# A graph kernel on one Trainium2 core: the edge-block bounds move to GpSimd's queue, and half of the row table is zeroed, in part inside the loop

## The chip, the cores and the metric

The kernel runs on one core of one Trainium2 chip. The metric is the device time of one execution in microseconds, the median of several runs. The profile is one execution, recorded by the hardware; its span is the time from the first to the last instruction of the core.

The core has five engines, each with an instruction queue of its own: TensorE (PE, matmuls), VectorE (DVE), ScalarE (ACT), GpSimd (POOL) and SyncE (SP, which here issues most DMAs). DMAs of all queues run on the same 16 DMA engines.

## The reference, cut to what matters

Two graph layers over 50000 nodes and 50000 edges (`src`, `dst`, sorted by `dst`), 128 channels:

```
h = relu(layernorm(x))
x = x + L0(h)                      # messages h[src] * filter(edge), summed by dst, then an MLP
h = relu(layernorm(x))
neigh = h[dst] @ W_neigh.T + b_neigh
agg = segment_sum(neigh, src)      # summed by src
x = x + h @ W_self.T + b_self + agg / max(count, 1)
```

The second sum goes by `src`, which is not sorted. The kernel therefore sorts the rows `neigh` into bins by `src` through a table in device memory.

## The kernel before, in words

Nodes and edges are padded to 98 quads of 512. There are three stages, each a block that all engines enter and leave through a barrier.

**Setup.** SP loads indices, weights and constants, then writes zeros over the row table `row_dram` in device memory. That table has 196 bins (one per 256 nodes) of `BCAP` = 320 slots, each slot of 130 words (128 channels, a count, the index). The zeros go out in seven DMAs (`ZERO_DMAS`, line 395) from the tile `pads`, which DVE sets to zero; each source row of 364 words is repeated 25 times. Behind them in SP's queue stands a round trip: it waits for `starts_ready`, stores the first edge of each block (`starts`, a product of DVE at line 466) to `off_dram` (line 398), waits, loads it back as one row into `start_row` (line 400), and waits again. The row is used later as addresses of windows.

Meanwhile DVE and ACT make one-hots of the edges' bins (lines 447, 591 and 594), PE counts edges per bin and unit with them (line 567), and DVE checks that every assumption holds (`violations`, among them that no bin has more than 320 rows) and computes the bases of each bin (lines 512 to 518). At the end it writes `flag`. All engines read `flag` behind the barrier: with no violation they take the quick branch, otherwise a slow one without bins. GpSimd gathers the keys of 5 tiles (line 535) and splits four bias rows (`bf2`, `bm2`, `bself`, `bneigh`) into three bf16 parts each, for biases added by PE; the fourth is made but not used by PE.

**The loop.** A software pipeline of 98 quads over 112 steps; each engine's queue holds the stages of different quads in a fixed order. In step s: GpSimd gathers quad s of x (line 820), DVE takes its statistics (line 854), ACT its roots (lines 1098, 1104) and two steps later the normed rows (line 1108), and so on down to the scatter of quad s - 14 into the row table (line 833). In the first seven steps PE, DVE and ACT also compute the rank of each edge in its bin (lines 1222, 1223, 1001, 1126). The first steps are written out. SP's part of a step (line 90 is its counter of passed waits) loads edge weights every second step (line 728), loads x for the residual, windows and keys, and stores messages (line 744) and rows, in this order of lags: x 8, y 11, edge weights 0, windows 6, keys 11, hidden windows 12, message store 3, h1 store 10. In steps 0 to 2 only the edge weights exist. GpSimd waits for `table_zeroed` once, ahead of the scatter of quad 0 in step 14.

**The last stage** loads each bin's slots back, sums them by one-hot matmuls and writes the result.

Of the kernel before, what the change touches and what calls it, by code (L numbers as in the profile page):

```python
# [9 lines left out]
C = 128  # L10
P = 128
QT = 4
QROWS = QT * P
# [18 lines left out]
BINS = ROWS // BIN  # L32
# [3 lines left out]
RW = C + 2  # L36
TABLE2_ROWS = BINS * BCAP
ZERO_DMAS = 7
ZERO_RUN = 364
ZERO_RUNS = TABLE2_ROWS * RW // (P * ZERO_RUN * ZERO_DMAS)  # L40
GROUP = 64
GROUPS = -(-QUADS // GROUP)
ACT_UNITS = QUADS // 7
# [123 lines left out]
def gnn_kernel(nc, ins, out_dram):  # L167
# [5 lines left out]
    with ExitStack() as ctx:  # L173
        def sb(name, shape, dt=f32):
            return ctx.enter_context(nc.sbuf_tensor(name, shape, dt))
# [83 lines left out]
        half_bit = sb("half_bit", [P, TILES])  # L259
        slot0 = sb("slot0", [P, TILES])  # L260
        reach = sb("reach", [P, TILES // 2, WT])
        bias3 = sb("bias3", [P, 4, QROWS], bf16)
        ones3 = sb("ones3", [P, P], bf16)

        iota4 = sb("iota4", [P, QROWS])
# [28 lines left out]
        n2_stored = [s4(f"stored{p}") for p in range(2)]  # L294
        n2_agg, capped, rc_ready, cm_ready = s4("agg_ready"), s4("capped"), s4("rc_ready"), s4("cm_ready")
        n2_yb, n2_out = s4("yb_ready"), s4("out_ready")

        def zero_parts(table, width, n_rows):

# [6 lines left out]
        with ExitStack() as sems:  # L306
# [32 lines left out]
            too_many = sems.enter_context(nc.sbuf_tensor("too_many", [QUADS, 2, QT], f32))  # L339
            neg_key = sems.enter_context(nc.sbuf_tensor("neg_key", [P, TILES], f32))  # L340
            apart = sems.enter_context(nc.sbuf_tensor("apart", [P, TILES // CHUNKS, QUADS], f16))
            violations = sems.enter_context(nc.sbuf_tensor("violations", [P, 8], f32))
            violated = sems.enter_context(nc.sbuf_tensor("violated", [P, 1], f32))
            part = sems.enter_context(nc.sbuf_tensor("part", [P, 12, C], f32))
            partb = sems.enter_context(nc.sbuf_tensor("partb", [P, 12, C], bf16))
            columns = sems.enter_context(nc.sbuf_tensor("columns", [P, TILES], i32))
            columnf = sems.enter_context(nc.sbuf_tensor("columnf", [P, TILES], f32))
            bins = sems.enter_context(nc.sbuf_tensor("bins", [P, TILES], i32))
# [8 lines left out]
            both = sems.enter_context(nc.sbuf_tensor("both", [P, QUADS], i32))  # L357
            upper = sems.enter_context(nc.sbuf_tensor("upper", [P, QUADS], f32))
            lower_n = sems.enter_context(nc.sbuf_tensor("lower_n", [P, QUADS], f32))
            over = sems.enter_context(nc.sbuf_tensor("over", [P, 3, QUADS], f32))  # L360
            base = sems.enter_context(nc.sbuf_tensor("base", [P, GROUPS, QT, QUADS], f32))
            base_int = sems.enter_context(nc.sbuf_tensor("base_int", [P, GROUPS, QT, QUADS], i32))
            base_parts = sems.enter_context(nc.sbuf_tensor("base_parts", [P, GROUPS, QT, QUADS], i32))
# [11 lines left out]
            @block.sync  # L375
            def _(sp):
                for t, a in ((cur[:], ins["dst_flat"][0:ROWS].rearrange("(p t) -> p t", p=P)),
                             (nxt[:], ins["dst_flat"][1:ROWS + 1].rearrange("(p t) -> p t", p=P)),
                             (ends[:, 0, :], ins["tile_first"].partition_broadcast(P)),
                             (ends[:, 1, :], ins["tile_last"].partition_broadcast(P)),  # L380
                             (first_row[0:1, :], ins["tile_first"].unsqueeze(0))):
                    sp.dma_start(t, a).then_inc(dst_loaded, 16)
                sp.dma_start(consts[:], ins["consts"]).then_inc(consts_loaded, 16)
                sp.dma_start(src_nat[:], ins["src_nat"]).then_inc(src_loaded, 16)
                sp.dma_start(iota4[:], ins["iota4"]).then_inc(src_loaded, 16)
                for t, name in weights:
                    sp.dma_start(t[:], ins[name]).then_inc(weights_loaded, 16)
                for t, name in rows:
                    sp.dma_start(t[:], ins[name].partition_broadcast(P)).then_inc(weights_loaded, 16)

                sp.wait_ge(zeros_set, 1)
                sp.dma_start(msg_dram[ROWS:ROWS + SPAN, :].rearrange("(p w) c -> p (w c)", p=HALF), pads[0:HALF, 0:WT * MW]).then_inc(pads_set, 16)
                sp.dma_start(h1_dram[ROWS:ROWS + SPAN, :].rearrange("(p w) c -> p (w c)", p=HALF), pads[0:HALF, 0:WT * C]).then_inc(pads_set, 16)
                for k in range(ZERO_DMAS):
                    sp.dma_start(row_dram.rearrange("r c -> (r c)").rearrange("(k p r n) -> k p r n", k=ZERO_DMAS, p=P, n=ZERO_RUN)[k, :, :, :],
                                 pads[:, 0:ZERO_RUN].unsqueeze(1).to_broadcast([P, ZERO_RUNS, ZERO_RUN])).then_inc(table_zeroed, 16)
                sp.wait_ge(starts_ready, 1)
                sp.dma_start(off_dram.rearrange("(p g) -> p g", g=QT), starts[:, 0:QT]).then_inc(starts_out, 16)
                sp.wait_ge(starts_out, 16)
                sp.dma_start(start_row[0:1, :], off_dram.unsqueeze(0)).then_inc(starts_in, 16)  # L400
                sp.wait_ge(starts_in, 16)
                sp.wait_ge(pads_set, 16 * 2)
                sp.wait_ge(weights_loaded, 16 * (len(weights) + len(rows)))

            @block.vector
            def _(dve):
# [98 lines left out]
                link(nc.vector.tensor_scalar(upper[:], upper[:], FIELD, None, ALU.mult))  # L505
                link(nc.vector.tensor_tensor(lower_n[:], both[:], upper[:], ALU.subtract))
                nc.vector.tensor_scalar(over[:, 1, :], upper[:], float(BCAP), None, ALU.is_gt)
                link(nc.vector.tensor_scalar(over[:, 2, :], lower_n[:], float(BCAP), None, ALU.is_gt))
                link(nc.vector.tensor_reduce(out=violations[:, 5:8], in_=over[:], axis=AX.X, op=ALU.add))

                nc.vector.tensor_reduce(out=violated[:], in_=violations[:], axis=AX.X, op=ALU.add).then_inc(violated_ready, 1)
                link(nc.vector.tensor_copy(base[:, :, 0, :], psum[:, 4:4 + GROUPS, 0:QUADS]))
# [10 lines left out]
            @block.gpsimd  # L523
            def _(pool):
                done = [0]

                def link(ins_):

                    done[0] += 1
                    ins_.then_inc(pool_chain, 1)  # L530
                    pool.wait_ge(pool_chain, done[0])

                pool.wait_ge(tiles_found, 1)
                for g in range(QT + 1):
                    nc.gpsimd.indirect_dma_start(
                        out=tile_keys[:, g, :], out_offset=None, in_=ins["dst_tiles"],
                        in_offset=bass.IndirectOffsetOnAxis(ap=tile_idx[:, g:g + 1], axis=0)).then_inc(tiles_in, 16)
                pool.wait_ge(weights_loaded, 16 * (len(weights) + len(rows)))
                for k, b in enumerate((bf2, bm2, bself, bneigh)):
                    link(nc.gpsimd.tensor_copy(partb[:, 3 * k, :], b[:]))  # L540
                    link(nc.gpsimd.tensor_copy(part[:, 3 * k, :], partb[:, 3 * k, :]))
                    link(nc.gpsimd.tensor_tensor(part[:, 3 * k + 1, :], b[:], part[:, 3 * k, :], ALU.subtract))
                    link(nc.gpsimd.tensor_copy(partb[:, 3 * k + 1, :], part[:, 3 * k + 1, :]))
                    link(nc.gpsimd.tensor_copy(part[:, 3 * k + 2, :], partb[:, 3 * k + 1, :]))
                    link(nc.gpsimd.tensor_tensor(part[:, 3 * k + 2, :], part[:, 3 * k + 1, :], part[:, 3 * k + 2, :], ALU.subtract))
                    link(nc.gpsimd.tensor_copy(part[:, 3 * k + 1, :], partb[:, 3 * k + 1, :]))
                    link(nc.gpsimd.tensor_scalar(part[:, 3 * k, :], part[:, 3 * k, :], third[:, 0:1], None, ALU.mult))
                    link(nc.gpsimd.tensor_scalar(part[:, 3 * k + 1, :], part[:, 3 * k + 1, :], third[:, 1:2], None, ALU.mult))
                    link(nc.gpsimd.tensor_tensor(part[:, 3 * k, :], part[:, 3 * k, :], part[:, 3 * k + 1, :], ALU.add))
                    link(nc.gpsimd.tensor_scalar(part[:, 3 * k + 2, :], part[:, 3 * k + 2, :], third[:, 2:3], None, ALU.mult))  # L550
                    link(nc.gpsimd.tensor_tensor(part[:, 3 * k, :], part[:, 3 * k, :], part[:, 3 * k + 2, :], ALU.add))
                    nc.gpsimd.tensor_copy(bias3[:, k, :].rearrange("p (t c) -> p t c", t=QT), part[:, 3 * k, :].unsqueeze(1).broadcast_to([P, QT, C]))

            @block.tensor
            def _(pe):
# [82 lines left out]
        with nc.If(unfit == 0):  # L638
# [8 lines left out]
            with ExitStack() as sems:  # L647
# [73 lines left out]
                def _(sp):  # L721
# [68 lines left out]
                    def step(s, even, odd, pair, slot, late):  # L790
                        if there(s - 8):
                            load_x(s - 8, even)
                        if there(s - 11) and not kept(s - 11, late):
                            store_y(s - 11, odd)
                        if even == 0 and there(s):
                            load_ew(pair)
                        if there(s - 6):
                            load_windows(s - 6, even)
                        if there(s - 11):
                            load_keys(s - 11, odd)  # L800
                        if there(s - 12):
                            load_hidden(s - 12, even)
                        if there(s - 3):
                            store_msg(s - 3, odd)
                        if there(s - 10):
                            store_h1(s - 10, even)
                    over_steps(sp, step)
                    for p in range(2):
                        sp.wait_ge(h1_stored[p], 16 * (QUADS // 2))
# [1503 lines left out]
```

## Time and profile before

| | before |
|---|---|
| runs (us) | 1713.0, 1713.23, 1710.95 |
| median (us) | 1713.0 |
| span of the profiled execution (us) | 1698.8 |
| setup, to the barrier (us) | 0 to 121.3 |
| loop and last stage (us) | 122 to 1698.8 |

The profiled execution has no time of its own beside its span; 1713.0 - 1698.8 = 14.2 us is what lies around the span, by the median. The setup is 7% of the span. It is read best from the timeline and the barrier's rows (line 306), since busy shares over the whole span say little about it.

### The profile page before, as it was taken

The numbers are of one execution on the slowest core, as the hardware profiler recorded it, in microseconds if no ns is written. First come the engines' busy times: TensorE is split into PE (matmuls) and PEld (weight loads), VectorE is DVE, ScalarE is ACT, GpSimd is POOL, SyncE is SP. The second block draws the span as 40 slices with busy tenths as digits, with TensorE's granted clock in tenths as the row PEclk, the third lists the DMA queues.
The fourth block names the chain that finished last, engine by engine and source line by source line (L and its number), as shares of the span: only waits on it lengthen the run. The fifth ranks groups of instructions, "written<-read, shape, count | busy, mean of one in ns | idle before, by whom it ended". The sixth has DMA issues, their size and how long they took to land. (4 is left out here: it accounts for less than half of the span.)

```text
span 1698.8 us, 50848 instructions
## 1 busy us (share of the span) xinstructions
PE 1503.3 (88%) x14320; PEld 1171.8 (69%) x14320; DVE 1365.2 (80%) x4546; ACT 1077.7 (63%) x2460; POOL 1023.8 (60%) x943
## 2 busy tenths in 40 slices
PE   1427779999999999999999999999999975999997
PEld 0113356777777777777777777777778764888886
DVE  8926668878888888888888888888888854999996
ACT  5904568777777777777777777777777421444443
POOL 5103224766666666666666667766765354777776
PEclk9658879999999999999999999999999987999999
DMA  9981236777777777777777777777776644999997
GB/s 272 340 257 42 53 101 193 213 210 224 216 218 220 220 226 216 225 218 223 224 214 228 215 220 207 197 205 204 198 208 184 185 138 147 285 281 281 282 280 211
DMA packets 302227, 360.15 MB, mean 212 GB/s; under 512 B 41068, under 2 KB 229742, under 8 KB 302132
## 3 DMA queue, kind: packets, MB, share of 16 engines
q1 hardware_dynamic: 225140, 281.29, 56.3%
q0 software_dynamic: 25248, 52.08, 10.9%
q10 hardware_dynamic: 51744, 25.70, 5.0%
q8 instruction: 38, 0.62, 0.2%
q14 instruction: 57, 0.47, 0.1%
HBM read 206.74 MB, written 152.17 MB: 211 GB/s over the span
## 5 line engine op out<-in xcount | busy, mean ns | idle before, releaser
L820 POOL DMA_INDIRECT xg<-in_x,srcs x392 | 405.6, 1035 | 406.7 <-issue 268.2
L833 POOL DMA_INDIRECT row_table<-row_out,posq x392 | 384.9, 982 | 165.1 <-issue 115.5
L1405 PE MATMUL psum<-bin_rows,bin_hot 64*128 64x129 f32 x3920 | 247.3, 278 | 37.3 <-DVE bin_hot L1377 36.2
L1405 PEld LDWEIGHTS psum<-bin_rows,bin_hot 64*128 64x128 f32 x3920 | 229.0, 189 | 55.6 <-DVE bin_hot L1377 41.7
L1215 PE MATMUL psum<-hotT,hwin 64*128 64x128 f32 x2352 | 160.9, 284 | 5.6 <-issue 4.2
L1108 ACT ACTIVATE xn<-xg,shift,roots 128x128 f32<-128x128 f32 x392 | 161.2, 492 | 6.6 <-DVE shift L892 6.3
L1203 PE MATMUL psum<-hot,win 64*128 64x128 f32 x2352 | 159.0, 282 | 6.3 <-DVE hot L922 6.3
L1114 ACT ACTIVATE nhT<-psum 128x512 f32<-128x512 f32 x98 | 58.5, 597 | 167.0 <-PE psum L1187 159.4
L1215 PEld LDWEIGHTS psum<-hotT,hwin 64*128 64x128 f32 x2352 | 142.2, 191 | 17.9 <-issue 7.3
L1203 PEld LDWEIGHTS psum<-hot,win 64*128 64x128 f32 x2352 | 140.2, 189 | 18.4 <-issue 6.5
L1377 DVE TENSOR_TENSOR bin_hot<-iota,bin_rel 128x1280 f32<-128x1280 f32 x98 | 146.2, 1492 | 4.5 <-DVE bin_rel L1374 0.2
L1181 PEld LDWEIGHTS psum<-wneigh,comb 128*128 128x128 f32 x784 | 95.7, 192 | 74.8 <-issue 72.0
L1194 PE MATMUL psum<-basis,wf 50*128 50x512 f32 x196 | 115.3, 670 | 14.9 <-DVE su L899 14.7
L1421 ACT ACTIVATE x<-psum,inverse 128x128 f32<-128x128 f32 x200 | 57.0, 367 | 103.1 <-DVE inverse L1387 103.1
L1181 PE MATMUL psum<-wneigh,comb 128*128 128x128 f32 x784 | 114.2, 289 | 4.5 <-ACT comb L1114 3.0
L1181 PE MATMUL psum<-wf,su 128*128 128x128 f32 x784 | 115.4, 291 | 0.0
L1181 PE MATMUL psum<-wm,nsu 128*128 128x128 f32 x784 | 113.6, 288 | 0.0
L1266 PE MATMUL psum<-aggs,wm 128*128 128x512 f32 x196 | 111.0, 648 | 2.2 <-ACT aggs L1114 2.2
L932 DVE TENSOR_SCALAR h1s<-x,mvs,roots 128x128 f32<-128x128 f32 x392 | 112.3, 365 | 0.6
L1181 PEld LDWEIGHTS psum<-wf,su 128*128 128x128 f32 x784 | 96.5, 194 | 22.6 <-issue 22.6
L1181 PEld LDWEIGHTS psum<-wm,nsu 128*128 128x128 f32 x784 | 94.9, 191 | 22.2 <-issue 22.2
L1181 PE MATMUL psum<-wlin,hT 128*128 128x128 f32 x784 | 106.9, 281 | 0.5 <-ACT hT L1114 0.4
(183 smaller groups left out, 3216.7 us busy)
## 6 DMA issues: line engine op xcount, KB each, us to landing
win<-msg_table SPq DMA_DIRECT2D x392, 96.8 KB
hwin<-h_table SPq DMA_DIRECT2D x392, 96.0 KB
row_table<-pads SPq DMA_DIRECT2D x7, 4550.0 KB, 36.5
bin_rows<-row_table SPq DMA_DIRECT2D x98, 325.0 KB, 4.1
msg_table<-msgw SPq DMA_DIRECT2D x98, 258.0 KB
nx<-in_x_nodes SPq DMA_DIRECT2D x98, 256.0 KB
h_table<-h1s SPq DMA_DIRECT2D x98, 256.0 KB
y_table<-ys SPq DMA_DIRECT2D x61, 256.0 KB
```

The costliest lines, as they stand in the source:

```text
L820: nc.gpsimd.indirect_dma_start(out=xg[:, par, t, :], out_offset=None, in_=ins["x"], in_offset=bass.IndirectOffsetOnAxis(ap=srcs[:, par, t: ...
L833: nc.gpsimd.indirect_dma_start(out=row_dram, out_offset=bass.IndirectOffsetOnAxis(ap=posq[:, par, t:t + 1], axis=0), in_=row_out[:, par, t ...
L932: last = nc.vector.tensor_scalar(h1s[:, par, t, :], x1[:, par, t, :], mv_[:, t, 0:1], nrstd[:, t:t + 1], ALU.subtract, ALU.mult)
L1108: last = nc.scalar.activation(out[:, t, :], source[:, t, :], ACT.Relu, bias=shift_[:, t:t + 1], scale=rstd_[:, t:t + 1])
L1114: nc.scalar.activation(out, ps, func).then_inc(done, 1)
L1181: last = nc.tensor.matmul(ps[:, t * P:(t + 1) * P], left[:, t * P:(t + 1) * P], weights_[:], start=(b is None), stop=(b is None or t == QT ...
L1194: nc.tensor.matmul(u_ps[:], wf1[at:at + BASIS, :], basis[at:at + BASIS, slot, :], start=True, stop=True).then_inc(e_u, 1)
L1203: last = nc.tensor.matmul(tile_ps(agg_at, 2 * g + h), win[half_of(h), par, g, w, 0:C], hot[half_of(h), par, g, w, :], start=(w == 0), stop ...
L1215: last = nc.tensor.matmul(tile_ps(rows_at, 2 * g + h), hwin[half_of(h), par, g, w, :], hotT[half_of(h), par, g, w, :], start=(w == 0), sto ...
L1266: nc.tensor.matmul(nu_ps[:], wm1[:], aggs[:], start=True, stop=True).then_inc(n_u, 1)
L1377: nc.vector.tensor_tensor(bin_hot[:, par, :, :], iota4[:, 0:BIN].unsqueeze(1).broadcast_to([P, BT, BIN]), bin_rel[:].unsqueeze(2).broadcas ...
L1405: last = nc.tensor.matmul(bank[2 * slot + b][:, h * MW:(h + 1) * MW], bin_hot[half_at(b), slot % 2, w, h * P:(h + 1) * P], bin_rows[half_a ...
```

## The change

Four edits:

- SP's round trip of the block starts goes to GpSimd's queue, behind its bias chains.
- The first 160 slots (`BMIN`) of a bin are no longer zeroed, only slots 160 to 319. A zero DMA covers 28 bins, reads 64 of the 128 partitions of `pads` (the lower and the upper half in turn) and writes runs of 325 words. Four of the seven go out in the setup, three at the ends of SP's steps 1, 2 and 3 of the loop.
- DVE checks that both bins of every column have at least 160 rows (two more comparisons, and reductions over 5 and 10 columns in place of 3 and 8).
- GpSimd makes three bias chains, without `bneigh`; `part`, `partb` and `bias3` shrink.

```diff
-ZERO_RUN = 364
-ZERO_RUNS = TABLE2_ROWS * RW // (P * ZERO_RUN * ZERO_DMAS)
+ZERO_EARLY = 4
+ZERO_BINS = BINS // ZERO_DMAS
+BMIN = BCAP // 2
+ZERO_RUN = (BCAP - BMIN) * RW // HALF_P
...
+        def zero_rows(sp, k):
+
+            piece = row_dram[k * ZERO_BINS * BCAP:(k + 1) * ZERO_BINS * BCAP, :].rearrange("(b s) c -> b s c", s=BCAP)
+            part = slice(HALF_P * (k % 2), HALF_P * (k % 2) + HALF_P)
+            sp.dma_start(piece.rearrange("b s c -> b (s c)")[:, BMIN * RW:BCAP * RW].rearrange("b (p n) -> p b n", p=HALF_P),
+                         pads[part, 0:ZERO_RUN].unsqueeze(1).to_broadcast([HALF_P, ZERO_BINS, ZERO_RUN])).then_inc(table_zeroed, 16)
...
-                for k in range(ZERO_DMAS):
-                    sp.dma_start(row_dram.rearrange("r c -> (r c)").rearrange("(k p r n) -> k p r n", k=ZERO_DMAS, p=P, n=ZERO_RUN)[k, :, :, :],
-                                 pads[:, 0:ZERO_RUN].unsqueeze(1).to_broadcast([P, ZERO_RUNS, ZERO_RUN])).then_inc(table_zeroed, 16)
-                sp.wait_ge(starts_ready, 1)
-                sp.dma_start(off_dram.rearrange("(p g) -> p g", g=QT), starts[:, 0:QT]).then_inc(starts_out, 16)
-                sp.wait_ge(starts_out, 16)
-                sp.dma_start(start_row[0:1, :], off_dram.unsqueeze(0)).then_inc(starts_in, 16)
-                sp.wait_ge(starts_in, 16)
+                for k in range(ZERO_EARLY):
+                    zero_rows(sp, k)
...
-                link(nc.vector.tensor_scalar(over[:, 2, :], lower_n[:], float(BCAP), None, ALU.is_gt))
-                link(nc.vector.tensor_reduce(out=violations[:, 5:8], in_=over[:], axis=AX.X, op=ALU.add))
+                nc.vector.tensor_scalar(over[:, 2, :], lower_n[:], float(BCAP), None, ALU.is_gt)
+                nc.vector.tensor_scalar(over[:, 3, :], upper[:], float(BMIN), None, ALU.is_lt)
+                link(nc.vector.tensor_scalar(over[:, 4, :], lower_n[:], float(BMIN), None, ALU.is_lt))
+                link(nc.vector.tensor_reduce(out=violations[:, 5:10], in_=over[:], axis=AX.X, op=ALU.add))
...
-                for k, b in enumerate((bf2, bm2, bself, bneigh)):
+                for k, b in enumerate((bf2, bm2, bself)):
...
+                pool.wait_ge(starts_ready, 1)
+                pool.dma_start(off_dram.rearrange("(p g) -> p g", g=QT), starts[:, 0:QT]).then_inc(starts_out, 16)
+                pool.wait_ge(starts_out, 16)
+                pool.dma_start(start_row[0:1, :], off_dram.unsqueeze(0)).then_inc(starts_in, 16)
+                pool.wait_ge(starts_in, 16)
...
+                        if at_first(s, ZERO_DMAS - ZERO_EARLY + 1) and s >= 1:
+                            zero_rows(sp, ZERO_EARLY + s - 1)
```

## Rows read from the trace of the kernel before

**Rows 1.** The head of the profile's page.

```profile
span 1698.8 us, 50848 instructions
```

**Rows 2.** Busy time by window: window, length, PE, PEld, DVE, ACT, POOL, PE clock, DMA share, GB/s.

```profile
0.00:122.00 122.00, 31.46 (x110) 13.58 (x110) 84.20 (x300) 62.26 (x176) 29.54 (x61) 0.75 0.96 300
...
250.00:1410.00 1160.00, 1125.13 (x9849) 878.33 (x9846) 957.32 (x3592) 832.80 (x1673) 752.59 (x745) 0.99 0.72 208
```

**Rows 3.** Timeline, 93 to 125 us, SP's queue (SPq): start, duration, engine, line, what.

```profile
82.52 14.38 SPq L395 DMA_DIRECT2D row_table<-pads  x1
...
96.95 12.84 SPq L398 DMA_DIRECT2D block_starts<-starts  x1
...
119.75 0.23 SPq L400 DMA_DIRECT2D start_row<-block_starts  x1
...
122.00 1.19 SPq L728 DMA_DIRECT2D ew<-in_ew_pairs  x2
```

**Rows 4.** Line 306, the setup's barrier: ns min/median/max, first and last start in us.

```profile
L306 DVEq DRAIN  x1: 661/661/661, 96.9 to 96.9; - x1
...
L306 SPq DRAIN  x1: 7/7/7, 121.2 to 121.2; - x1
...
L306 DVEq EVENT_SEMAPHORE  x1: 21/21/21, 121.3 to 121.3; - x1
```

**Rows 5.** Line 395, the issues of zeros: ns min/median/max, first and last start.

```profile
L395 SPq DMA_DIRECT2D row_table<-pads x7: 603/13452/14382, 17.5 to 82.5; - x7
```

**Rows 6.** Busy time by window, a stretch in which only zeros run.

```profile
104.00:110.00 6.00, 0.00 (x0) 0.00 (x0) 0.00 (x0) 0.00 (x0) 0.00 (x0) 0.50 1.06 344
```

**Rows 7.** Timeline of DVE in the setup: the block starts and the last checks.

```profile
59.09 0.17 DVE L466 CAST starts<-startf 98x5 int32<-98x5 f32 x1
...
92.69 0.21 DVE L508 TENSOR_SCALAR over<-lower_n 128x98 f32<-128x98 f32 x1
92.94 0.46 DVE L509 TENSOR_REDUCE violations<-over 128x3 f32<-128x294 f32 x1
```

**Rows 8.** Tile tile_keys: GpSimd's issues, their landing; last, the fourth's landing alone.

```profile
L535 POOL DMA_INDIRECT tile_keys<-in_dst_tiles,tile_idx x5: 945/1071/1112, 14.6 to 20.1; - x5
...
DMA to landing us min/median/max: 4.2/6.6/8.2
...
DMA to landing us min/median/max: 7.7/7.7/7.7
```

**Rows 9.** Timeline of POOL: the chain of bneigh, first and last of 13.

```profile
42.06 0.29 POOL L540 CAST partb<-bneigh 128x128 bf16<-128x128 f32 x1
...
48.34 0.61 POOL L552 CAST bias<-part 128x512 bf16<-128x512 f32 x1
```

**Rows 10.** Line 447, DVE's one-hots, from 42 to 49 and 49 to 56.4 us.

```profile
L447 DVE TENSOR_SCALAR shared<-iota_h,columnf,packed_one x25: 297/370/759, 41.4 to 48.9; 128x98 f16<-128x98 f16 x25
...
L447 DVE TENSOR_SCALAR shared<-iota_h,columnf,packed_one x35: 293/296/302, 48.9 to 56.2; 128x98 f16<-128x98 f16 x35
```

**Rows 11.** Timeline, step 0: first and fourth gather of x, DVE's statistics.

```profile
124.36 1.04 POOL L820 DMA_INDIRECT xg<-in_x,srcs  x1 [75.40 <-DVE srcs L850]
...
128.21 0.94 POOL L820 DMA_INDIRECT xg<-in_x,srcs  x1 [0.30 <-issue]
...
131.14 0.87 DVE L854 BATCH_NORM_STATS2 stats<-xg 128x6 f32<-128x128 f32 x4
```

**Rows 12.** Timeline, steps 1 to 4: what the loop's later zeros would meet.

```profile
143.40 0.86 DVE L854 BATCH_NORM_STATS2 stats<-xg 128x6 f32<-128x128 f32 x4
...
164.70 0.94 POOL L820 DMA_INDIRECT xg<-in_x,srcs  x1 [0.30 <-issue]
165.24 1.11 SPq L728 DMA_DIRECT2D ew<-in_ew_pairs  x2
173.86 0.86 DVE L854 BATCH_NORM_STATS2 stats<-xg 128x6 f32<-128x128 f32 x4
180.97 0.71 ACT L1074 ACTIVATE junk<-ew,cols 128x512 f32<-128x512 f32 x1
```

More of the change, by code:

```diff
@@ L261, in gnn_kernel @@
         reach = sb("reach", [P, TILES // 2, WT])
-        bias3 = sb("bias3", [P, 4, QROWS], bf16)
+        bias3 = sb("bias3", [P, 3, QROWS], bf16)
         ones3 = sb("ones3", [P, P], bf16)
@@ L341, in gnn_kernel @@
             apart = sems.enter_context(nc.sbuf_tensor("apart", [P, TILES // CHUNKS, QUADS], f16))
-            violations = sems.enter_context(nc.sbuf_tensor("violations", [P, 8], f32))
+            violations = sems.enter_context(nc.sbuf_tensor("violations", [P, 10], f32))
             violated = sems.enter_context(nc.sbuf_tensor("violated", [P, 1], f32))
-            part = sems.enter_context(nc.sbuf_tensor("part", [P, 12, C], f32))
-            partb = sems.enter_context(nc.sbuf_tensor("partb", [P, 12, C], bf16))
+            part = sems.enter_context(nc.sbuf_tensor("part", [P, 9, C], f32))
+            partb = sems.enter_context(nc.sbuf_tensor("partb", [P, 9, C], bf16))
             columns = sems.enter_context(nc.sbuf_tensor("columns", [P, TILES], i32))
@@ L359, in gnn_kernel @@
             lower_n = sems.enter_context(nc.sbuf_tensor("lower_n", [P, QUADS], f32))
-            over = sems.enter_context(nc.sbuf_tensor("over", [P, 3, QUADS], f32))
+            over = sems.enter_context(nc.sbuf_tensor("over", [P, 5, QUADS], f32))
             base = sems.enter_context(nc.sbuf_tensor("base", [P, GROUPS, QT, QUADS], f32))
```

## The prediction, made before the changed kernel was run

> **What bounds the kernel now.** The profile shows a span of 1698.8 us [rows 1]; the runs shown have a median of 1713.0 us, so 14.2 us lie around the span. The profile has no other time of its own execution, so I make the sum on the span and take its result off 1713.0. I first cut the span into stages with the view of busy time in windows [rows 2]. In the long middle stage (250 to 1410 us) PE is busy for 1125 of 1160 us, and the change touches nothing there. In the setup stage (0 to 122 us) no compute engine is busy for more than 84 of 122 us, yet the DMA share is 0.96. This is a stage with one late transfer rather than a busy engine.
>
> Which one, the timeline around its end shows [rows 3]. SP issues the last piece of zeros at 82.52 and is held in that issue for 14.38 us. Only then does it come to the store of the block starts at 96.95 (held 12.84 us), whose data land behind all zeros; the reload goes out at 119.75 and the loop's first load at 122.00. The rows of the barrier say the same [rows 4]: DVE, the last compute engine, has drained at 96.9 + 0.66 = 97.55, SP drains at 121.2, and all pass at 121.3. The setup waits 23.7 us for SP alone, and SP for its own queue.
>
> Why SP is held: seven pieces of 28 bins x 320 slots x 130 words x 4 bytes = 4.66 MB each; the first issue takes 0.6 us, the median 13.45 us, because the queue behind it is full [rows 5]. While nothing but zeros runs, they move at 344 GB/s [rows 6], so one old piece needs 13.5 us.
>
> **The change, part by part.**
> *Pieces of zeros.* A piece now has 28 bins x 160 slots x 130 words x 4 = 2.33 MB, half of the old one. At the rate of [rows 6] it takes 6.8 us. Four of them from 17.5 us on [rows 5] are done about 27 us later, near 47 us, and SP reaches the barrier before that. Even at half that rate (13.5 us each) they end near 74 us, still ahead of DVE.
>
> *Bounds through GpSimd.* The block starts are written by DVE at 59.09 [rows 7]. GpSimd then issues a store, waits for it, issues the reload and waits again. The trace has no plain store from this queue; the nearest rows are its five gathers of tile keys, issued in 0.95 to 1.11 us and landed 4.2 to 8.2 us after issue, with zeros in flight [rows 8]. Two of the slowest end at 59.3 + 2 x 8.2 = 75.7 us. Below them, zero cost is the other end. Both lie under DVE's 97.55, so this costs nothing; DVE's chain is the cover. Behind GpSimd's new waits nothing is queued but the barrier.
>
> *One bias chain fewer.* The chain of bneigh runs on GpSimd from 42.06 to 48.95 [rows 9]. It looks like free work, but DVE's packed one-hots beside it show otherwise [rows 10]: 25 start between 41.4 and 48.9 us (one every 0.31 us, the longest 759 ns), while in the stretch right behind, with GpSimd idle, 35 start in 7.3 us (one every 0.215 us, none over 302 ns). In 6.9 us DVE gets 22 done; at the quick pace it needs 2.1 us less. DVE is the last engine, PE's counts wait for its last one-hots, so I count all of it: -2.1 us.
>
> *New checks.* Two more comparisons of 128x98, at most 0.21 us each [rows 7], overlapped to about 0.12, and a reduction over 490 elements in place of 294: 0.46 us grows by some 0.2. Together +0.45 us on DVE's chain.
>
> *The barrier.* DVE becomes last: 97.55 - 2.1 + 0.45 = 95.9, and passing 0.1 us later gives 96.0 in place of 121.3 [rows 4]. That is **-25.3 us**. What follows the barrier (branch, first loads) keeps its own time.
>
> *Three pieces in the loop.* SP issues them at the ends of steps 1, 2 and 3. Steps 0 and 1 are nearly empty on SP, so the first piece follows the very first two loads of edge weights (issued from 122.00 on old time [rows 3]): it goes out at about 123.2 and fills the DMA engines until about 132. The second follows the next edge weights a few us later, until about 139. The issue itself costs SP 0.6 us with an empty queue [rows 5]. Who is hurt: GpSimd's first gather of x. Its fourth transfer is issued at 128.21 and DVE takes the rows at 131.14 with no idle before [rows 11], so an undisturbed one lands in 2.9 us or less. With zeros in flight the five gathers of tile keys needed 4.2 to 8.2 us, and the fourth of them, issued when the zeros had begun, 7.7 us [rows 8]. I take 7.7, since here too four gathers of the same queue follow each other under zeros: 128.21 + 7.7 = 135.9, **+4.8 us**. DVE's queue is in order: behind that wait stand the next ranks, and PE's ranks and ACT's roots wait for these, so it is paid in full, once. Its ends are 0 (it lands in time after all) and 8.2 - 2.9 = 5.3 us at the full rate of zeros.
>
> The second gather has more room: DVE comes to it at 143.40 [rows 12], and its last issue is 5 us behind the first gather's, so 133.2 + 8.2 = 141.4 is in time. The third piece goes out behind the first message store, at about 165.2, and is done by 172 to 179. It meets the last gather issued at 164.70: 164.70 + 8.2 = 172.9, needed at 173.86; and the edge weights issued at 165.24 are needed by ACT only at 180.97 [rows 12]. So these cost nothing, with 1 us to spare in each at the worst.
>
> **Sum:** -25.3 + 4.8 = -20.5 us. Span 1678.3, time 1713.0 - 20.5 = **1692.5 us**.
>
> **The rivals.**
> *A. The gather is not delayed.* For it: 5.3 us is worked out from gathers of other rows, whose queue may have suffered from weights loading too. Against it: the landing times climb, from 4.2 for the first to 7.7 for the fourth and 8.2 for the last, as the zeros fill the engines [rows 8]. Then the whole -25.3 stays: 1687.7 us.
>
> *B. A piece of zeros from 64 partitions moves slower than one from 128.* Each new piece reads half of pads; the old ones read all 128 partitions, and no row shows the rate from 64. By bounds: at half of 344 GB/s a piece takes 13.5 us, so every packet of zeros that a gather waits behind takes up to twice as long. The gathers of tile keys landed 14.6 + 4.2 = 18.8 to 20.1 + 8.2 = 28.3 us, four steps of 2.4 us each [rows 8]. At twice that, 4.8 us, the fourth gather of x (the first is issued at 124.36 [rows 11]) lands at 124.4 + 4.2 + 3 x 4.8 = 143.0, 11.9 us late in place of 4.8: 1713.0 - 25.3 + 11.9 = 1699.6 us. A rate in between gives about 1696. The Trainium skill has a rule that speaks for this rival ("SBUF — State Buffer", "Door 1: The DMA port swizzle"): the lower or upper 64 partitions reach only 8 of the 16 ports, and two transfers on the two halves don't make up for it. By its limit of about 218 GB/s, which is an estimate here, a piece would take 10.7 us; no row here shows it.
>
> *C. GpSimd's round trip becomes the last.* If its store had to wait until DVE is at its last checks, at 92.69 [rows 7], two transfers of 8.2 us each end at 109.1, the barrier opens 13.1 us later than I say, and the time is 1692.5 + 13.1 = 1705.6. Against it: the tile keys' issues stood beside the same one-hots and took at most 1.11 us, little over the shortest, 0.95 [rows 8]. The Trainium skill's warning on this ("SBUF — State Buffer", "SBUF: two separate sides", the trap that DVE blocks DMA) is that such DVE work keeps GpSimd from writing descriptors; the issues in this trace show next to nothing of it.
>
> *D. Slower than before: the strided zeros crawl.* The new pieces write 1300 bytes, then jump by a whole bin of 166 KB. If that, with 64 partitions, took a piece over 20 us, the four early ones would reach past the barrier (17.5 + 4 x 20 = 97.5), the loop's first loads would stand behind them in SP's queue, and each further us on a piece costs 4 us. From 26 us a piece (90 GB/s, about a quarter of [rows 6]) the gain is gone; at 30 us the time is about 1713 - 25.3 + 40 = 1728 us. Nothing in the profile points to so low a rate: the seven old pieces hold 344 GB/s with packets of 1456 bytes.
>
> That the change doesn't do what it says would mean that the count check sends the kernel to its other branch. By the reference's indices, with the padding, the 196 bins hold 216 to 300 rows each, all over 160 and under 320, so I give that nothing.
>
> **How the numbers follow.** Forecast 0.52 (1689.5 to 1695), A 0.13, B 0.25, C 0.04, D 0.06 with all that I haven't seen. The range runs from A (1687.7, less the 2 us by which the lowest of the shown runs lies under their median) to B's far end with 1 us for rooms that close: 1686 to 1701. C and D lie over it. A measurement of this kernel can tell about 0.2% (3.4 us) from no change. Forecast, A, B and C are all faster by more than that: 0.94; D holds the rest, 0.02 for no change that shows and 0.04 for slower.
>
> **What would show it.** The barrier passes near 96.0 us with DVE's drain as the last; the one-hots between 42 and 49 us stand 0.215 us apart; GpSimd's two transfers are done by 76. In the loop DVE waits for the gather of x once, some 5 us, right after the first ranks, and not in steps 2 to 5; the zeros last 7 us a piece, or 11 to 13.5 for B. The stretch from barrier to end is longer by the gather's wait alone. I am wrong if the barrier's last drain is another engine's, or if the stages behind 250 us old time grow.

## The result, and the profile after

The changed kernel took **1685.0 us** (median; 1684.4 to 1688.1) beside 1712.4 us for the kernel before (1711.0 to 1713.2): a ratio of 0.984, 95% interval 0.982 to 0.986. Forecast were 1692.5 us and a range of 1686 to 1701, so the sign was right and the time lies 1 us under the range. The profiled execution took 1685.1 us, 1.7 us more than its span:

```profile
span 1683.4 us, 50838 instructions
```

Beside [rows 1] the span is 15.4 us shorter, not the 27.3 us by which the medians differ. That gap is taken up below.

Busy time by window, changed kernel (window, length, PE, PEld, DVE, ACT, POOL, PE clock, DMA share, GB/s):

```profile
0.00:97.00 97.00, 29.67 (x110) 12.89 (x110) 83.06 (x302) 62.26 (x175) 24.67 (x50) 0.81 0.58 137
...
104.00:110.00 6.00, 3.56 (x17) 1.24 (x16) 1.66 (x4) 2.81 (x16) 4.39 (x5) 1.00 0.99 206
```

Beside [rows 2] the setup is 25 us shorter, with nearly the same DVE time and far less DMA. Its end shows in the barrier, now line 315 (ns min/median/max, first and last start in us):

```profile
L315 SPq DRAIN  x1: 150/150/150, 44.9 to 44.9; - x1
L315 POOLq DRAIN  x1: 642/642/642, 68.9 to 68.9; - x1
...
L315 DVEq DRAIN  x1: 659/659/659, 95.9 to 95.9; - x1
...
L315 DVEq EVENT_SEMAPHORE  x1: 21/21/21, 96.7 to 96.7; - x1
```

SP, the last one in [rows 4], drains 51 us ahead of DVE; DVE's drain ends at 96.6 and all pass at 96.7 instead of 121.3, **24.6 us earlier**. GpSimd with its new round trip has drained at 69.5 (68.9 + 0.64); its timeline shows the two transfers (start, duration, engine, line, what, [idle before <- what ended it]):

```profile
58.09 0.68 POOL L560 DMA_DIRECT2D block_starts<-starts  x1 [16.02 <-DVE starts L469]
66.94 0.55 POOL L562 DMA_DIRECT2D start_row<-block_starts  x1 [8.16 <-DMA block_starts<-starts]
```

DVE's own gain shows in the packed one-hots, line 450 now, from 42 to 49 us (compare [rows 10]), and its cost in the checks (compare [rows 7]):

```profile
L450 DVE TENSOR_SCALAR shared<-iota_h,columnf,packed_one x34: 299/302/757, 41.4 to 48.9; 128x98 f16<-128x98 f16 x34
```

```profile
91.37 0.20 DVE L512 TENSOR_SCALAR over<-upper 128x98 f32<-128x98 f32 x1
91.49 0.20 DVE L513 TENSOR_SCALAR over<-lower_n 128x98 f32<-128x98 f32 x1
91.73 0.66 DVE L514 TENSOR_REDUCE violations<-over 128x5 f32<-128x490 f32 x1
```

34 one-hots start where 25 did. Each added comparison costs the 0.12 us to the next start, and the reduction grew from 0.46 to 0.66 us. In the loop SP's queue holds the other three pieces, and DVE waits for the first gather of x (SP's timeline, then DVE's):

```profile
97.38 1.18 SPq L739 DMA_DIRECT2D ew<-in_ew_pairs  x2
98.59 0.65 SPq L304 DMA_DIRECT2D row_table<-pads  x1
102.50 2.86 SPq L739 DMA_DIRECT2D ew<-in_ew_pairs  x2
105.40 2.25 SPq L304 DMA_DIRECT2D row_table<-pads  x1
...
145.22 0.66 SPq L304 DMA_DIRECT2D row_table<-pads  x1
```

```profile
113.23 0.88 DVE L867 BATCH_NORM_STATS2 stats<-xg 128x6 f32<-128x128 f32 x4 [6.56 <-DMA xg<-in_x,srcs]
...
125.80 0.86 DVE L867 BATCH_NORM_STATS2 stats<-xg 128x6 f32<-128x128 f32 x4
```

Two pieces go out within 7 us of each other, right behind the first edge weights. The window 104 to 110 above shows what they do: the DMA engines are full, at 206 GB/s instead of the 344 of [rows 6]. The first statistics wait 6.56 us, the second not at all. From the barrier to the end of the span take 1586.7 us, where the kernel before had 1577.5: 9.2 us more, of which the wait is 6.6. The rest is taken up below.

### The profile page after: what moved, and what is told of

The parts are those of the page before. It is cut to its first block and busy times, and to the rows that moved or that the text cites. A ratio compares the mean times of both kernels' runs of the same rounds, so it can differ in the third digit from the quotient of the medians.

```text
span 1683.4 us, 50838 instructions
## 1 busy us (share of the span) xinstructions
PE 1500.5 (89%) x14320; PEld 1170.8 (70%) x14320; DVE 1366.2 (81%) x4548; ACT 1078.6 (64%) x2460; POOL 1019.7 (61%) x932
```

## The experiments

**The kernel before, again.** No edit; 1713.0 us, the median of three runs, is the number that the forecast stands on.

> The kernel before, unchanged, for more executions and a second trace. The profiled execution of before has a span of 1698.8 us while its runs have a median of 1712.4 us; the changed kernel's profiled run has 1683.4 us of span and 1685.1 us of time, so only 1.7 us lie around a span. Theory V: executions of before differ, and the profiled one was quick; then the spans of the new runs lie near 1710 us, and the trace shows in which stage the 11 us or so come on. If it is the setup (zeros at less than 344 GB/s), the barrier passes near 132 us in place of 121.3; if it is the loop, the barrier stays at 121.3 and the loop's steps are longer. Rival F: something outside the span costs before 12 us more than the changed kernel; then the span is again near 1699 us with a time near 1712.

Measured: 1702.4 us over 12 runs, and 1702.2 over 23 beside them, from 1696.2 to 1711.1. The span of each run lies 1.6 to 2.9 us under its time, never 14; a run with exactly the span of [rows 1], 1698.8 us, took 1700.4. By this the profiled execution before the change was no 1713 us run, and "14.2 us lie around the span" was wrong. Neither theory V nor rival F came out: the spans lie near 1700 us and so do the times, and only one of the 35 runs reached 1711.

**All seven half pieces in the setup.**

```diff
-ZERO_EARLY = 4
+ZERO_EARLY = 7
```

> The changed kernel, but all seven half pieces of zeros go out in the setup, none in the loop. Theory: the loop's first gather waits 6.6 us for its rows because two pieces of zeros run beside it; without them the wait is gone and the time falls by about 6.6 us against the changed kernel, to some 1678 us (ratio to before 0.980). Seven pieces at 10.9 us end near 17.8 + 76 = 94 us, about 3 us ahead of the first loads of the loop. Rival: the wait comes from a slow start of the gather queue itself after the setup; then DVE still waits some 6 us and the time stays at 1685.

Measured: 1678.2 us beside 1702.2, ratio 0.987 (0.985 to 0.989). DVE's timeline and the issues of zeros:

```profile
109.16 0.86 DVE L867 BATCH_NORM_STATS2 stats<-xg 128x6 f32<-128x128 f32 x4
```

```profile
L304 SPq DMA_DIRECT2D row_table<-pads x7: 653/10784/11158, 18.1 to 66.2; - x7
```

The statistics have no idle before them: without pieces in the loop the wait is gone. SP is held 10.8 us for a piece, issues the last at 66.2, and is not late for the barrier, which passes at 98.8 us with DVE last. The time is the 1678 us that was expected, but beside a kernel before of 1702.2, so the ratio is not the expected 0.980.

**The round trip on GpSimd, with the old zeros.** The kernel before, with this alone:

```diff
-                sp.wait_ge(starts_ready, 1)
-                sp.dma_start(off_dram.rearrange("(p g) -> p g", g=QT), starts[:, 0:QT]).then_inc(starts_out, 16)
...
+                pool.wait_ge(starts_ready, 1)
+                pool.dma_start(off_dram.rearrange("(p g) -> p g", g=QT), starts[:, 0:QT]).then_inc(starts_out, 16)
...
```

> The kernel before with one edit: the round trip of the block starts on GpSimd's queue; all zeros stay whole and in the setup, four bias chains, no new checks. Theory 1: SP comes to the barrier as soon as its last piece is accepted, near 97 us, and the barrier passes near 97.6; but the loop's first loads of edge weights stand in SP's queue behind some 20 us of zeros and land near 118 us, so ACT's first basis waits and most of the gain is given back: 5 to 8 us faster than before. Rival: loads and zeros share the DMA engines but not a queue order that matters; then only the gather's wait of some 7 us is given back and the time falls by 16 us.

Measured: 1700.5 us, ratio 1.000 (0.998 to 1.002): no gain at all, although the barrier passes at 98.0. The lines of SP, ACT and DVE behind it:

```profile
98.86 25.61 SPq L729 DMA_DIRECT2D ew<-in_ew_pairs  x4
...
122.54 0.72 ACT L1075 ACTIVATE junk<-ew,cols 128x512 f32<-128x512 f32 x1 [19.23 <-DMA ew<-in_ew_pairs]
...
127.50 1.87 DVE L1002 TENSOR_REDUCE posf<-psum 128x4 f32<-128x392 f32 x3 [21.77 <-PE psum L1224]
```

The loop starts 23 us earlier and its first four loads of edge weights sit for 25.6 us in SP's queue behind the zeros; ACT waits 19.2 us for them, and behind it PE, and DVE 21.8 us for PE. A wait was moved from ahead of the barrier to behind it. Expected were 5 to 8 us: theory 1 had the mechanism, but even that rest was given back.

**Full zeros read from 64 partitions.** The kernel before, each piece with the same bytes in the same 1456-byte runs, from half of the partitions, lower and upper half in turn:

```diff
-ZERO_RUNS = TABLE2_ROWS * RW // (P * ZERO_RUN * ZERO_DMAS)
+ZERO_RUNS = TABLE2_ROWS * RW // (HALF_P * ZERO_RUN * ZERO_DMAS)
...
-                                 pads[:, 0:ZERO_RUN].unsqueeze(1).to_broadcast([P, ZERO_RUNS, ZERO_RUN])).then_inc(table_zeroed, 16)
+                                 pads[HALF_P * (k % 2):HALF_P * (k % 2) + HALF_P, 0:ZERO_RUN].unsqueeze(1).to_broadcast([HALF_P, ZERO_RUNS, ZERO_RUN])).then_inc(table_zeroed, 16)
```

> The kernel before with one edit: each piece of zeros is read from 64 of the 128 partitions of pads (lower and upper half in turn), 50 repeats of 364 words in place of 25; same bytes, same runs of 1456 bytes, same order in the table. Theory P (partitions): the rate falls from 344 GB/s to the 206 to 219 GB/s that the changed kernel's half pieces show; a piece takes 22 us, the seven end near 175 us, and the kernel is some 55 us slower than before. Rival S (the stride of a bin between runs of 1300 bytes slows the changed kernel's pieces): here the runs follow each other, the rate stays near 344 GB/s and the time that of before.

Measured: 1758.2 us in a single run beside 1702.2, 56 us slower. The trace puts it in the setup: its barrier passes at 176.9 us instead of 121.3, and from there to the end it takes 1579.7 us, near the 1577.5 of the kernel before. Windows, and the issues:

```profile
100.00:140.00 40.00, 0.00 (x0) 0.00 (x0) 0.00 (x0) 0.00 (x0) 0.00 (x0) 0.50 0.98 216
```

```profile
L395 SPq DMA_DIRECT2D row_table<-pads x7: 597/21755/22542, 17.9 to 121.2; - x7
```

With nothing else running, 64 partitions give 216 GB/s at a DMA share of 0.98, against 344 in [rows 6]; a piece takes 21.8 us instead of 13.5. The strided target of the change is not needed for it. Nor is the number of repeats of a source row: it is 50 here and 28 in the changed kernel, at 206 to 216 GB/s, and 25 in the kernel before, at 344.

**The changed kernel, a second and a third time.** No edit; the two comparisons ran on two chips.

> The changed kernel, unchanged, beside more runs of before on the same chip as the runs below. In the first comparison before had a median of 1712.4 us and the changed kernel 1685.0, 27.3 us apart, while the two traces are 15.4 us apart (1698.8 and 1683.4); on another chip before had 1702.2. Theory V: the two kernels' distance by the runs is 16 to 20 us where both are run often on one chip, and the first median of before was high. Rival: the distance stays at 27 us, and the trace of before is the odd one. The loop's first gather should again be waited for by some 6.6 us and the barrier pass near 96.7 us (98.3 if PE counts the last one-hots at its lower clock, as it did with all pieces early).

> The changed kernel a third time, for its distance from before. If the 16 us of the second comparison hold, 1686 to 1690 us beside 1702 to 1705 of before, a ratio near 0.990; if the 27 us of the first do, 1675 to 1678, near 0.984. Its first statistics wait 6.3 to 6.6 us for the gathered rows either way.

Measured: 1688.7 us beside 1704.7, ratio 0.990 (0.988 to 0.991), and 1688.8 beside 1701.3, ratio 0.992 (0.990 to 0.994). The distances are 16.0 and 12.4 us, against 27.3 in the first comparison. The changed kernel itself moved by 4 us over the three comparisons, the kernel before by 11. Statistics of step 0 waited 6.27 and 6.18 us. The first of the two profiles also passes the barrier 1.8 us later, at 98.5. PE's last counts of one-hots there, and then in the first profile of the changed kernel:

```profile
83.25 4.15 PE L578 MATMUL psum<-shared,ends_h 128*128 128x392 f16 x14 [1.28 <-DVE shared L450]
```

```profile
83.67 2.50 PE L578 MATMUL psum<-shared,ends_h 128*128 128x392 f16 x14 [1.87 <-DVE shared L450]
```

From 80 to 86 us the granted clock is 0.50 in the one, the lower level of 1.2 GHz, and 0.91 on average in the other, mostly 2.4 GHz: 4.15 and 2.50 us for the same 14 matmuls, and DVE's last checks stand behind them. In both PE had just waited for DVE (1.28 and 1.87 us). Two more profiles of half pieces have these 14 matmuls at 4.13 us (all early) and 4.17 us (all early with SP's trip), both at a granted clock of 0.58 on average, and their barriers too pass late, both at 98.8.

**All early, again, beside the changed kernel.**

> The changed kernel with all seven half pieces in the setup, once more beside the changed kernel on one chip. Theory: 4 to 7 us faster than the changed kernel, since the wait for the first gather (6.6 us) is gone; the barrier passes at 96.7 or 98.8 us by PE's clock. Rival: the two are equal within 1 us, the wait is made up later.

Measured: 1680.4 us, ratio 0.987 (0.985 to 0.989), on the chip where the changed kernel took 1688.7: 8.3 us better than it.

**All seven half pieces in the setup, and the round trip back on SP.**

```diff
-ZERO_EARLY = 4
+ZERO_EARLY = 7
...
+                sp.wait_ge(starts_ready, 1)
+                sp.dma_start(off_dram.rearrange("(p g) -> p g", g=QT), starts[:, 0:QT]).then_inc(starts_out, 16)
...
-                pool.wait_ge(starts_ready, 1)
-                pool.dma_start(off_dram.rearrange("(p g) -> p g", g=QT), starts[:, 0:QT]).then_inc(starts_out, 16)
...
```

> All seven half pieces in the setup, and the round trip of the block starts back on SP's queue behind them: halving alone, without GpSimd. Theory: the zeros end near 95 us, the block starts land behind them near 97, the reload near 98, and the barrier passes at 98 to 99.5 us: within 3 us of the kernel with the trip on GpSimd, though the move of the trip is half of the change. Rival: being queued behind the zeros costs as in before (23 us from acceptance to landing), and the barrier passes near 110 us; then the time is some 11 us worse than with the trip on GpSimd.

Measured: 1679.7 us, ratio 0.986 (0.984 to 0.988), the same as with the trip on GpSimd. SP's timeline, and its drain:

```profile
77.66 10.25 SPq L406 DMA_DIRECT2D block_starts<-starts  x1
97.22 0.23 SPq L408 DMA_DIRECT2D start_row<-block_starts  x1
```

```profile
L315 SPq DRAIN  x1: 7/7/7, 98.7 to 98.7; - x1
```

Here SP is last again, but only by 0.1 us, as DVE's drain ends at 98.6. DVE is late itself in this profile, behind the 14 matmuls of 4.17 us; beside a DVE that is done at 96.6, as in the first profile of the changed kernel, SP would be last by some 2 us. Against [rows 3] the reload goes out 22.5 us earlier, with no help from GpSimd.

**Four bias chains.** The changed kernel with the chain of bneigh put back, and the sizes of the three tiles that the chains fill:

```diff
...
-                for k, b in enumerate((bf2, bm2, bself)):
+                for k, b in enumerate((bf2, bm2, bself, bneigh)):
```

> The changed kernel with GpSimd's fourth bias chain (bneigh) put back, and with the sizes of before for the tiles it fills. Theory: DVE's one-hots between 42 and 49 us start every 0.31 us in place of 0.215, its chain ends 2.1 us later and the barrier passes 2 us later than in the changed kernel of this chip, unless PE's clock moves it by 1.6 us the other way; the time rises by 2 us, too little to tell from run to run. Rival: the pace of the one-hots at that time has another cause (the zeros of before); then they keep 0.215 us and the barrier its time. The loop from the first to the last scatter takes 1112 to 1114 us in the two kernels with half pieces and 1109.6 to 1110.5 us in the kernels with whole ones; if the tiles' places make that, it is 1110 us here.

Measured: 1690.5 us beside the changed kernel's 1688.7; intervals of the ratios overlap, so the trace decides:

```profile
L450 DVE TENSOR_SCALAR shared<-iota_h,columnf,packed_one x25: 297/370/758, 41.3 to 48.8; 128x98 f16<-128x98 f16 x25
```

The 25 one-hots of [rows 10] are back. The cast that follows the last of them starts at 57.01 instead of 54.97, 2.0 us later, and DVE's copy of PE's counts at 88.22 instead of 86.21, again 2.0. The barrier passes at 99.8, 3.1 us later; the other 1.1 us come between that copy and DVE's next (92.73 instead of 89.62), where PE's clock is 0.54 from 90 to 94 us and DVE waits for PE's small matmuls 2.54 us instead of 1.45. The expectation's other question, whether the tiles' places make the loop longer, is answered below.

**The three late pieces two steps later**, at the ends of steps 3 to 5 instead of 1 to 3.

```diff
-                        if at_first(s, ZERO_DMAS - ZERO_EARLY + 1) and s >= 1:
-                            zero_rows(sp, ZERO_EARLY + s - 1)
+                        if at_first(s, ZERO_DMAS - ZERO_EARLY + 3) and s >= 3:
+                            zero_rows(sp, ZERO_EARLY + s - 3)
```

> The changed kernel, its three pieces of zeros in the loop moved from steps 0 to 2 to steps 3 to 5. Theory: the 6.6 us are the gathers of step 0 sharing the DMA engines with the pieces, and later gathers are asked for steps ahead, so the wait goes, no other gather is waited for, and the time is that of all pieces early: 4 to 9 us below the changed kernel of this batch. Rival: the pieces cost the same wherever they stand; then the statistics of one of steps 3 to 6, or an activation that uses the edge weights there, show a new wait of about 6 us, and the time is that of the changed kernel within 2 us.

Measured: 1678.5 us beside 1701.3, ratio 0.986 (0.984 to 0.988), and 10.4 us under the changed kernel on the same chip. SP's timeline, then DVE's:

```profile
140.37 0.66 SPq L304 DMA_DIRECT2D row_table<-pads  x1
...
156.47 0.65 SPq L304 DMA_DIRECT2D row_table<-pads  x1
...
170.97 0.65 SPq L304 DMA_DIRECT2D row_table<-pads  x1
```

```profile
107.14 0.86 DVE L867 BATCH_NORM_STATS2 stats<-xg 128x6 f32<-128x128 f32 x4
...
232.68 0.87 DVE L867 BATCH_NORM_STATS2 stats<-xg 128x6 f32<-128x128 f32 x4 [2.58 <-DMA xg<-in_x,srcs]
```

The same pieces still run in the loop, spread over 31 us instead of two of them within 7, and the first statistics wait for nothing. The first wait for a gather comes at 232.68, long after the last piece; the kernel before has one like it, 2.55 us at 255.73. So the place of the pieces cost the time, not that they run in the loop.

## Why the prediction was right or wrong

**The barrier: right within 0.7 us.** Predicted was a pass at 96.0 with DVE last, measured 96.7, so 24.6 us saved instead of 25.3. Two of the three terms hold in full: the checks, 0.24 + 0.20 = 0.44 us, where 0.45 were; GpSimd's round trip done at 69.5 us, with 75.7 as the bound. The third, the chain of bneigh, gave DVE's one-hots the 2.0 us (2.1 were counted), but not "all of it" arrived: DVE's copy of PE's counts starts at 86.21 instead of 87.65, 1.4 us earlier, and the 0.6 us between are most of the 0.7 by which the barrier is late. Rival C falls: GpSimd's issues took 0.68 and 0.55 us. Of the trap that the Trainium skill names ("SBUF — State Buffer", "SBUF: two separate sides") nothing shows in these two rows.

**What each part is worth.** The working put the 25.3 us on the change as a whole. The runs divide it: GpSimd's queue alone gave nothing, since it moved the wait behind the barrier, and with halved zeros, all in the setup, and three chains the trip can stay on SP's queue. The halving carries the change. The chain of bneigh is worth 1.4 to 2 us at the barrier by the traces, too little for the times to show.

**The rate of the zeros: wrong, in the step "at the rate of [rows 6] it takes 6.8 us".** That rate was read from transfers out of 128 partitions and taken over to 64. Measured are 206 GB/s beside gathers and 216 alone, so 10.8 us a piece. Rival B was the case, and with it the rule of the Trainium skill ("SBUF — State Buffer", "Door 1: The DMA port swizzle") that was put beside it: half of the partitions stay near 218 GB/s, and the traces, with the lower and the upper half in turn, agree with 206 to 216. In the setup it cost nothing, since four pieces still end far ahead of DVE, as the working allowed for. Two ends in that working are 2 to 3 us too late as sums: 17.5 + 4 x 6.8 is 44.7, not 47, and 17.5 + 4 x 13.5 is 71.5, not 74; nothing hangs on them.

**The first gather's wait: the mechanism right, the term mis-sized.** It was counted at 4.8 us, from gathers that shared the engines with quick zeros; it is 6.2 to 6.6 us. Rival B's far end for the same wait, 11.9 us, was too much: twice the time a packet was too hard a bound. The second gather is in time and the wait comes once, as said. Rival A falls with the wait, and D with the 10.8 us of a piece, far under its 20.

**What follows the barrier: a term that was put at nothing.** "The stretch from barrier to end is longer by the gather's wait alone" doesn't hold. From the barrier to the end take 1577.5 and 1578.3 us in the two profiles of the kernel before, and 1586.7, 1589.6 and 1589.6 in the three of the changed one: 9 to 12 us more, of which the wait is 6.2 to 6.6. GpSimd's scatters into the row table cut the stretch in two (kernel before, changed kernel, all early again, four chains; first and last start):

```profile
L833 POOL DMA_INDIRECT row_table<-row_out,posq x392: 963/972/1087, 300.7 to 1410.3; - x196
```

```profile
L846 POOL DMA_INDIRECT row_table<-row_out,posq x392: 967/976/1271, 281.6 to 1394.0; - x196
```

```profile
L846 POOL DMA_INDIRECT row_table<-row_out,posq x392: 963/972/1065, 274.1 to 1387.1; - x196
```

```profile
L846 POOL DMA_INDIRECT row_table<-row_out,posq x392: 965/978/1147, 286.4 to 1399.5; - x196
```

From the barrier to the first scatter the kernel before takes 179.4 us and the changed one 184.9: 5.5 us more, which is the wait less 1 us (the other two profiles of the changed kernel take 186.9 and 186.8, those without pieces in the first steps 176.8 to 181.9). From the first scatter to the end of the span they take 1398.1 and 1401.8: 3.7 us more, long after the last zeros are issued. This second part does not come from the place of the pieces. All eight profiles with half pieces take 1401.1 to 1403.8 us for it, with pieces in the first steps, in later ones or in none, and the four with whole pieces 1398.1 to 1399.0. It is not the queue of the round trip either (1401.1 with half pieces and the trip on SP, 1399.0 with whole ones and the trip on GpSimd), nor the size of the tiles of the bias chains, which four chains put back (1402.8). So the prediction's own sign of being wrong, that "the stages behind 250 us old time grow", did show. What makes these some 4 us was not settled; all kernels with half pieces share the two checks and the slots that are not zeroed.

By the medians on one chip the early place costs 8.3 to 10.4 us (all early with the trip on GpSimd, the same with the trip on SP, and late pieces), 2 to 4 us more than the wait. The profiles, one execution each, don't show where these would be.

**The base: this step put the time out of the range.** The sum was made on a span of 1698.8 us and its result taken off 1713.0, on the belief that 14.2 us lie around the span. Only 1.6 to 2.9 us do, in every run on record. By that the profiled execution was a run of about 1700.5 us; on its own footing the same sum says 1700.5 - 20.5 = 1680.0 us. The profiled execution after took 1685.1, 5.1 us more, which are 0.7 at the barrier, 0.7 up to the first scatter (5.5 where 4.8 were counted) and 3.7 behind it. So by the spans the forecast gain was too large (20.5 us against 15.4), and the base too high by 1713.0 - 1700.5 = 12.5 us. The two errors have opposite signs: -12.5 + 5.1 is the miss of 7.4 us, and that it is not larger is chance.

Why the kernel before took 1711 to 1713 us in the first comparison stays open, as no trace of such a run exists. In the two later comparisons its medians were 8 and 11 us lower, and the change was worth 16.0 and 12.4 us, while the spans of the profiles, two before and three after, lie 11 to 16 us apart. How much of the first 27.3 us the change made is therefore not settled; medians and spans of all other comparisons speak for 11 to 16.

**What beats both kernels:** half zeros, with all pieces in the setup (1678.2 and 1680.4) or the late ones from step 3 on (1678.5): ratios of 0.987, 0.987 and 0.986 to the kernel before, some 23 to 24 us by the medians, about what the barrier gains.

## What to carry to other kernels

Before a predicted gain is subtracted from a median, check that the profiled execution belongs to the same runs: if span and time differ by more than a few us, say which of the two the sum belongs to. When a wait ahead of a barrier is taken away, look at what the same queue has to deliver right behind it; moving the waiter to another queue gains nothing as long as the bytes in front are the same. Fillers for idle DMA time should start after a loop's first loads and gathers have landed, not at its first step.

## What the runs showed of the hardware that was not expected

A read of 64 partitions reached 63% of the rate of 128 (216 against 344 GB/s) while the DMA engines showed as busy, 0.98: their busy share doesn't tell how fast they move. And the granted clock of PE in a stretch of 6 us (0.50 against 0.91) made a difference of 1.65 us between two executions of one kernel (4.15 against 2.50 us for the same 14 matmuls), and their barriers pass 1.8 us apart.
